# Router logits as eight more columns of the output projection: a macaron block (expert feed-forward, attention, expert feed-forward) on one core

## The chip, the cores and the metric

The kernel runs as one program on 1 of the 8 cores of one Trainium2 chip. The time is the device time of one launch in microseconds (us), taken over several runs; beside it there is one profiled execution, in which the span goes from the first to the last instruction. A core has five engines that run at their own pace and meet only at semaphores: PE (TensorE, matrix products; its weight loads are shown as PEld), DVE (VectorE), ACT (ScalarE), POOL (GpSimd) and SP (SyncE, which here only issues DMAs).

## The reference

The input x is 16 sequences of 256 tokens of 128 numbers, so 4096 tokens. Three layers follow one another, each on the layer-normalised x:

```
x = x + 0.5 * ffn(layernorm(x))      # first half
x = x + attention(layernorm(x))
x = x + 0.5 * ffn(layernorm(x))      # second half, same weights as the first
```

`ffn` is itself an attention followed by a mixture of experts. Its attention runs over the 16 sequences, for each of the 256 positions apart, which makes a causal softmax over 16 steps:

```
ln1 = _ln(hidden, ln1_weight, ln1_bias)
qkv = (ln1 @ qkv_weight.T).reshape(S, B, 8, 4 * 8)      # per group of heads: 2 q, 1 k, 1 v of 8
attn_out = softmax(causal(q @ k / sqrt(8))) @ v          # 16 heads, k and v shared by two
h = hidden + attn_out @ proj_weight.T
x2 = _ln(h, ln2_weight, ln2_bias)                        # 4096 x 128
probs = softmax(x2 @ router_weight)                      # 8 experts, top 2 of them
out = h + sum over the two chosen experts of p * (gelu(x2 @ w1[e]) @ w2[e])
```

Each expert takes at most 1280 tokens, in the order of the tokens. The two chosen experts of a token come from the eight logits x2 @ router_weight, and the weights of the two from the difference of the two largest.

## The kernel before, in words

Tokens stand in SBUF in 32 tiles of 128 (`NT` = 32), two tiles to each of the 16 steps s of the sequence axis (`HALVES` = 2). The program is: a first block that loads and prepares weights (from L213), `ffn_half(0)`, the attention layer (`attention_half`), `ffn_half(1)`. One `ffn_half` has two blocks.

**Projection block (L348 to L424).** Over 8 groups of 4 tiles: DVE normalises X into `stageZ` (L362), PE transposes it (L388), ACT scales and shifts it by the first norm's weight and bias into `stageT` (L410), PE multiplies by `WqT`, `WkT` (L395, L396) and `WvT` (L399), ACT keeps the residual H2 (L416) and q (L419), DVE keeps k (L369) and V (L372).

**Routing block (L1043 on).** Loops of S + 2 = 18 steps i are written out, one for each engine, in the order in which that engine is to work; each engine meets the others at counted semaphores only, and whatever stands behind a waiting instruction waits too. In step i DVE makes the products q·k for s = i (`qk_product`, L506), subtracts the maximum for s = i - 1 (`centre`), multiplies probabilities by V for s = i - 3 in two halves (`pv_product`, L531) and divides by the sum for s = i - 2 (`normalise`). PE sums the products over a head (`reduce_heads`, L594), turns them (`to_columns`, L607), sums the V products by transposed accumulation (`sum_pv`, L616) and projects (`project`, L625, with the residual added by a product with the identity, L627). `pv_product` waits for the `sum_pv` of the half before (`pv_used`), so DVE stands still when PE is late there.

Into this loop the choice of experts is woven for five batches of tiles, `BATCH` (L443): 12, 8, 4, 4 and 4 tiles. For each batch: `statistics` and `factors` of the second norm (DVE, L542 to L553), `normalised` (ACT, Z2 = normalised h, L727), `route` (PE: transpose of Z2, L637, and the product with the router weight, L645, with the scaled copy `scale_z2` on ACT between them, L710), `choose` (DVE: largest and second logit with their experts, L472 to L482), `rank` (PE, L658 to L664: places in the experts' queues), `keep_rows` (ACT, L721), `find_places` (DVE, L488 to L491), and then POOL scatters every tile of Z2 twice to the queue in DRAM (L699), 64 scatters in all. Where in the loop each stands is fixed by these lines:

```
NORM, CHOOSE, RANK = (10, 14, 16), (11, 15, 17), (12, 16)
```

and, for the rest, by the lines behind the loops (L573 to L583, L682 to L690, L786 to L798). When all scatters have landed, the experts begin (`load_chunk` waits for `scattered`, L829): PE is then busy for the rest of the half.

## Time and profile before

| | us |
|---|---|
| median of 3 runs (lowest, highest) | 1155.87 (1154.6, 1156.15) |
| the profiled execution, its own time | 1159.24 |
| its span | 1157.5 |
| PE, DVE, ACT, POOL busy | 874.9, 804.2, 410.8, 457.4 |
| mean granted clock of TensorE | 0.861 of full |

The page cuts the span in 40 slices of 28.9 us; a digit is the busy share in tenths:

```profile
PE   2877768529999904769999999597686752999990
DVE  5689698625555676868888888468969861555574
PEclk9978777759999966859999999898877775999996
```

The slices read like this: the first block and the projection of the first half (to 52 us), its routing (52 to 248), its experts (249 to 430), the attention layer (to 746), and the same again for the second half: projection (747 to 780), routing (780.6 to 973.9), experts and the final sum (975 to 1157). In the two routing stretches DVE has the high digits and PE the lower ones, in the experts it is the other way round.

### The profile page before, as it was taken

How to read it: one execution, taken by the hardware profiler on the slowest of the kernel's cores; microseconds unless marked ns; L12 is line 12 of the kernel's file. 1: busy time of each engine (PE TensorE's matmuls, PEld its weight loads, DVE VectorE, ACT ScalarE, POOL GpSimd, SP SyncE). 2: the span in 40 equal slices, each digit the busy share in tenths (PEclk: the TensorE clock that was granted, in tenths of full speed). 3: DMA queues.
4: the chain of work that ended last, by engine and by line, in shares of the span. 5: the costliest groups of instructions: out<-in, count | busy, mean ns of one | idle time of the engine just before them, and what ended most of it. 6: DMA issues, size and time to landing. Idle time of an engine off the chain costs nothing. (4 is left out here: it accounts for less than half of the span.)

```text
span 1157.5 us, 22789 instructions
## 1 busy us (share of the span) xinstructions
PE 874.9 (76%) x6923; PEld 686.1 (59%) x6923; DVE 804.2 (69%) x2423; ACT 410.8 (35%) x772; POOL 457.4 (40%) x500
## 2 busy tenths in 40 slices
PE   2877768529999904769999999597686752999990
PEld 1544546429999902446666666364364652999990
DVE  5689698625555676868888888468969861555574
ACT  1734232212222202525555555474433221222220
POOL 1000287644555580424333333200018765455551
PEclk9978777759999966859999999898877775999996
DMA  8997001013332240632211110000001101323226
GB/s 146 172 240 195 9 31 56 29 43 85 90 86 65 70 145 17 178 106 59 58 56 56 56 56 30 2 1 1 1 8 34 50 20 47 84 84 80 67 70 218
DMA packets 116881, 83.95 MB, mean 73 GB/s; under 512 B 18286, under 2 KB 106070, under 8 KB 115280
## 3 DMA queue, kind: packets, MB, share of 16 engines
q1 hardware_dynamic: 98400, 66.08, 22.6%
q0 software_dynamic: 9216, 12.40, 3.4%
q10 hardware_dynamic: 9200, 4.66, 1.5%
q8 instruction: 34, 0.56, 0.2%
q14 instruction: 31, 0.25, 0.1%
HBM read 42.74 MB, written 46.73 MB: 77 GB/s over the span
## 5 line engine op out<-in xcount | busy, mean ns | idle before, releaser
L699 POOL DMA_INDIRECT queue<-Z,put_at x128 | 169.1, 1321 | 308.7 <-DVE put_at L491 272.7
L967 POOL DMA_INDIRECT answers<-prodQ,answer_at x160 | 156.5, 978 | 169.6 <-DVE prodQ L940 124.2
L899 ACT ACTIVATE prodQ<-pair 128x1024 f32<-128x1024 f32 x80 | 81.9, 1024 | 251.7 <-PE pair L861 251.7
L861 PE MATMUL pair<-prodQ 128*128 128x256 f32 x640 | 157.1, 390 | 2.8 <-DVE prodQ L908 2.1
L1151 DVE TENSOR_REDUCE kT<-bank 128x3 f32<-128x384 f32 x256 | 134.8, 552 | 31.7 <-PE bank L1143 24.2
L871 PE MATMUL bank<-prodQ 128*128 128x128 f32 x1280 | 155.8, 275 | 0.0
L871 PEld LDWEIGHTS bank<-prodQ 128*128 128x128 f32 x1280 | 149.5, 192 | 0.1
L1385 POOL TENSOR_SCALAR_AFFINE_SELECT prodV<-prodV 128x512 f32<-128x512 f32 x128 | 81.8, 639 | 142.0 <-ACT prodV L1510 141.8
L908 DVE TENSOR_SCALAR prodQ<-bank,lnp 128x256 f32<-128x256 f32 x80 | 43.5, 544 | 128.9 <-PE bank L850 128.9
L861 PEld LDWEIGHTS pair<-prodQ 128*128 128x128 f32 x640 | 118.7, 196 | 17.8 <-DVE prodQ L908 2.1
L1510 ACT ACTIVATE prodV<-pair 128x768 f32<-128x768 f32 x128 | 103.5, 811 | 57.2 <-PE pair L1412 57.0
L531 DVE TENSOR_TENSOR prodV<-sc,V 128x128 f32<-128x128 f32 (+15 forms) x64 | 82.1, 1286 | 19.9 <-PE pair L616 19.7
L594 PE MATMUL bank<-prodQ,select 128*32 128x512 f32 x288 | 65.0, 795 | 36.8 <-DVE prodQ L506 36.7
L616 PE MATMUL pair<-ident,prodV 128*128 128x128 f32 x544 | 85.6, 313 | 7.4 <-DVE prodV L531 7.1
L1138 PE MATMUL bank<-causal,identb 128*128 128x256 bf16 x256 | 74.2, 290 | 15.3 <-DVE kT L1151 13.5
L616 PEld LDWEIGHTS pair<-ident,prodV 128*128 128x128 f32 x544 | 75.1, 166 | 12.3 <-DVE prodV L531 10.1
L506 DVE TENSOR_TENSOR prodQ<-qT,kT 128x512 f32<-128x512 f32 (+7 forms) x32 | 81.5, 2551 | 0.7 <-PEq L348 0.7
L940 DVE TENSOR_SCALAR prodQ<-bank,gates 128x128 f32<-128x128 f32 x160 | 48.7, 346 | 25.3 <-PE bank L871 22.4
L738 ACT ACTIVATE reduced<-bank 128x512 f32<-128x512 f32 (+3 forms) x48 | 28.5, 594 | 81.6 <-PE bank L594 81.6
L850 PE MATMUL bank<-ident,prodQ 128*128 128x128 f32 x160 | 31.7, 281 | 32.7 <-DMA prodQ<-queue 32.7
L1138 PEld LDWEIGHTS bank<-causal,identb 128*128 128x128 bf16 x256 | 25.2, 98 | 38.5 <-DVE kT L1151 32.5
L850 PEld LDWEIGHTS bank<-ident,prodQ 128*128 128x128 f32 x160 | 23.1, 146 | 41.3 <-DMA prodQ<-queue 32.9
(198 smaller groups left out, 1746.8 us busy)
## 6 DMA issues: line engine op xcount, KB each, us to landing
queue<-blank SPq DMA_DIRECT2D x2, 5280.0 KB, 36.3
prodQ<-queue SPq DMA_DIRECT2D x80, 132.0 KB, 2.5
answers<-blank SPq DMA_DIRECT2D x2, 4096.0 KB, 29.9
prodQ<-in_L_ffn_moe_w_dram SPq DMA_DIRECT2D x32, 256.0 KB, 3.1
prodQ<-q_parts SPq DMA_DIRECT2D x33, 128.0 KB
V<-answers SPq DMA_DIRECT2D x16, 256.0 KB, 7.0
kT<-answers ACTq DMA_DIRECT2D x16, 256.0 KB, 7.9
q_parts<-kT SPq DMA_DIRECT2D x16, 192.0 KB, 2.2
```

The lines of the kernel that those rows point to most:

```text
L506: dve.tensor_tensor(prodQ[s % 2][:, 0:n, :], bcast(qT[:, s, :], 1, n), kT[:, 0:n, :], ALU.mult).then_inc(prod_ready, 1)
L531: dve.tensor_tensor(prodV[a][:, 0:n, :].rearrange("p t (h d) -> p t h d", d=HD), bcast(sc[s % 4][:, a, 0:n, :], 3, HD), V[:, a:a + 2 * s + ...
L616: ins = pe.matmul(pO[:, a * P:(a + 1) * P], prodV[a][:, t, :], ident[:, :], start=(t == 0), stop=(t == s), is_transpose=True)
L699: pool.indirect_dma_start(queue, bass.IndirectOffsetOnAxis(ap=put_at[:, j, k:k + 1], axis=0), Z2[:, j, :], None, bounds_check=E * CAP - 1, ...
L861: ins = pe.matmul(st_ps[b][:, :, :].rearrange("p a c -> p (a c)")[:, f * CH:(f + 1) * CH], w1s[u][:, f * P:(f + 1) * P], xeT[b], start=Tru ...
L871: ins = pe.matmul(py[b][:, a * P:(a + 1) * P], hidden[b][:, f, a * P:(a + 1) * P], w2s[u][:, f, :], start=(f == 0), stop=(f == FC - 1))
L899: act.activation(hidden[q % 2].rearrange("p a b -> p (a b)"), st_ps[q % 2][:, :, :].rearrange("p a c -> p (a c)"), ACT.Gelu).then_inc(h_re ...
L967: pool.indirect_dma_start(answers, bass.IndirectOffsetOnAxis(ap=answer_at[q % NCH][:, a:a + 1], axis=0), ye[q % 2][:, a * D:(a + 1) * D], ...
L1138: pe.matmul(ps[:, 0:2 * P], identb[:, :], causal[:, :], start=True, stop=False, skip_group_check=True)
L1151: dve.tensor_reduce(mx3[:, h, :], s_bank[h % 2][:, 0:3 * P].rearrange("p (c t) -> p c t", c=3), AX.X, ALU.max, negate=True).then_inc(s_max, 1)
L1385: pool.affine_select(out=diag, in_=diag, compare_op=ALU.is_ge, fill=0.0, base=0, pattern=[[0, 4], [1, P]], channel_multiplier=-1)\
L1510: act.activation(PT[pr % 4][:, :, 0:3 * P], st_ps[pr % 2][:, :, 0:3 * P], ACT.Exp, scale=SCALE).then_inc(exp_done, 1)
```

## The change

1. **Logits.** The second norm is linear in h up to a factor and a shift per token. So h @ (router weight times norm weight, with its mean over the features taken off) gives the logits before the token's factor `r0`. The change makes `WpL`, the output projection with eight more columns, and carries the same eight columns for the residual in `H2`, which gets 136 columns per tile (`HW`). For the residual the columns come from the V product, whose weight `WvL` has 64 columns for V (the eight distinct v, no longer doubled) and 8 for the logits, with a factor `rho` per token. `choose` multiplies by `r0`, adds the shift, and works on. `route`, `scale_z2` and their semaphores go.
2. **Place of the choice.** `choose` stands in the step of its statistics, on DVE behind `normalise`; `rank`, `exp_gap`, `keep_rows` and `find_places` one step earlier; `normalised` on ACT at the end of its step. Batch 2 is now ranked inside the loop. Behind the loop the products of the last step stand ahead of the statistics of batch 3, and `find_places` of batch 3 behind the factors of batch 4. POOL also waits for `z2_ready`.
3. **First norm.** Its weight is multiplied into `WqT`, `WkT`, `WvL` once, its bias is added as `bq`, `bk`, `bv`. ACT's L410 is a plain copy, and the copies of q, k and the summed attention take a bias. The heads stand in another order (the first of each pair, then the second).
4. **First block.** The weights are now made by a chain over PE, ACT and POOL instead of six copies on DVE. The attention layer's four weights are no longer loaded there on ACT's queue, but on SP's queue at the start of the first routing block.
5. **End of the projection block.** DVE makes `rho` and the eight columns of `H2` (three instructions).

```diff
-                for W, w in ((Wqa, wq), (Wka, wk), (Wva, wv)):
-                    act.dma_start(W[:, :].rearrange("f (h e) -> f h e", e=HD), ...
-                act.dma_start(Woa[:, :], wo).then_inc(loads, 16)
+                act.wait_ge(proj_loaded, 16)
+                act.activation(proj_by_r...., proj_in...., ACT.Copy).then_inc(proj_turned, 1)
+                act.wait_ge(wt_ps, 1)
+                for r in range(2):
+                    act.activation(rawQ..., src[:, :, r * HD:(r + 1) * HD], ACT.Copy)
+                ...                                   # rawK, rawV the same, then WpL[:, 0:D]
+                act.wait_ge(made_ps, 1)
+                act.activation(made[:, :], banks[1][:, 0:2 * E + 3], ACT.Copy).then_inc(made_ready, 1)
+                act.wait_ge(pair_ps, 1)
+                act.activation(WpL[:, D:HW], banks[0][:, 0:E], ACT.Copy).then_inc(pair_ready, 1)
...
+                pool.wait_ge(raw_ready, 1)
+                pool.tensor_scalar(WqT[:, :], rawQ, lnp[:, 0:1], None, ALU.mult)
+                pool.tensor_scalar(WkT[:, :], rawK, lnp[:, 0:1], None, ALU.mult)
+                pool.tensor_scalar(WvL[:, 0:VC], rawV[:, 0:VC], lnp[:, 0:1], None, ALU.mult)
+                pool.wait_ge(made_ready, 1)
+                pool.tensor_tensor(WvL[:, VC:VW], routes[:, 0:E], made[:, 0:E], ALU.subtract).then_inc(folded, 1)
...
+                    dve.tensor_tensor(rho[:, :], variances[:, 1, :], r01[:, :], ALU.mult).then_inc(coef, 1)
+                    dve.tensor_tensor(rho[:, :], rho[:, :], r0[:, :], ALU.mult).then_inc(coef, 1)
+                    dve.tensor_tensor(H2[:, :, D:HW], V1[:, :, VC:VW], bcast(rho[:, :], 2, E), ALU.mult)
...
-                            ins = pe.matmul(pv[u][:, k * P:(k + 1) * P], stageT[u][:, k * P:(k + 1) * P],
-                                            WvT[:, :], start=True, stop=True)
+                            ins = pe.matmul(pv[u][:, k * VW:(k + 1) * VW], stageT[u][:, k * P:(k + 1) * P],
+                                            WvL[:, :], start=True, stop=True)
...
-                        act.activation(stageT[u][:, :], pz[u][:, :], ACT.Identity, bias=lnp[:, 1:2],
-                                       scale=lnp[:, 0:1]).then_inc(zT_ready, 1)
+                        act.activation(stageT[u][:, :], pz[u][:, :], ACT.Copy).then_inc(zT_ready, 1)
...
-            NORM, CHOOSE, RANK = (10, 14, 16), (11, 15, 17), (12, 16)
+            NORM, RANK = (10, 14, 16), (11, 15, 17)
...
-                dve.wait_ge(lg_ps, b // 4)
-                in_psum = plog[:, 0:(b - a) * E].rearrange("p (k e) -> p k e", e=E)
+                chain(dve.tensor_tensor(lg, H2[:, a:b, D:HW], bcast(r0[:, a:b], 2, E), ALU.mult))
+                chain(dve.tensor_tensor(lg, lg, bcast(logit_shift, 1, b - a), ALU.add))
...
-                    dve.tensor_tensor(prodV[a][:, 0:n, :].rearrange("p t (h d) -> p t h d", d=HD),
-                                      bcast(sc[s % 4][:, a, 0:n, :], 3, HD),
-                                      V[:, a:a + 2 * s + 1:2, :].rearrange("p t (h d) -> p t h d", d=HD),
+                    dve.tensor_tensor(prodV[a][:, 0:n, :].rearrange("p t (r g d) -> p t r g d", r=2, d=HD),
+                                      bcast(sc[s % 4][:, a, 0:n, :].rearrange("p t (r g) -> p t r g", r=2), 4, HD),
+                                      bcast(V1[:, a:a + 2 * s + 1:2, 0:VC]
+                                            .rearrange("p t (g d) -> p t g d", d=HD), 2, 2),
...
+                pv_product(S - 1, 0)
+                pv_product(S - 1, 1)
                 statistics(BATCHES - 2)
                 factors(BATCHES - 2)
-                pv_product(S - 1, 0)
-                pv_product(S - 1, 1)
-                find_places(choice_chain, BATCHES - 3)
                 choose(choice_chain, BATCHES - 2)
...
-                    due(NORM, i, route)
...
-                    due(NORM, i, normalised)
                     if 0 <= i - 1 < S:
                         exponentials(i - 1)
...
                         copy_summed(i - 3)
+                    due(NORM, i, normalised)
```

On PE, in the step that held the routing of batch 0 (L637 transposes of Z2, L645 products with the router weight; L616 sums of V products, L594 and L607 the heads' sums and their turning). Before:

```order
L616 MATMUL pair<-ident,prodV 128x128 x8
L607 MATMUL bank<-ident,reduced 128x128 x4
L607 MATMUL bank<-ident,reduced 128x64 x4
L637 MATMUL pair<-ident,Z 128x128 x4
L645 MATMUL pair<-Wr,stageT 128x8 x4
L637 MATMUL pair<-ident,Z 128x128 x4
L645 MATMUL pair<-Wr,stageT 128x8 x4
L637 MATMUL pair<-ident,Z 128x128 x4
L645 MATMUL pair<-Wr,stageT 128x8 x4
L616 MATMUL pair<-ident,prodV 128x128 x8
L594 MATMUL bank<-prodQ,select 32x512 x6
```

Between the two sums of eight tiles nothing is left but the turning; the rank of batch 0 (L698, L701 in the new numbering) comes next, and the eight columns show in the projection:

```order
L650 MATMUL bank<-prodQ,select 32x512 x6
L681 MATMUL pair<-WpL,attnT 128x136
L683 MATMUL pair<-H,ident 128x136
L681 MATMUL pair<-WpL,attnT 128x136
L683 MATMUL pair<-H,ident 128x136
L672 MATMUL pair<-ident,prodV 128x128 x9
L663 MATMUL bank<-ident,reduced 128x128 x4
L663 MATMUL bank<-ident,reduced 128x64 x4
L672 MATMUL pair<-ident,prodV 128x128 x9
```

So the sum over nine tiles, step 11's, is no longer behind the six groups of the routing.

On DVE, the end of step 10 and the start of step 11 after the change (L524 to L537 are `choose`, L562 `qk_product`, L543 to L546 `find_places`, L587 `pv_product`):

```order
L587 TENSOR_TENSOR prodV<-sc,V 128x1024
L576 TENSOR_REDUCE den<-sc 128x32
L578 RECIPROCAL den<-den 128x32
L579 TENSOR_TENSOR sc<-sc,den 128x2x144
L524 TENSOR_TENSOR logits<-H,factors 128x96
L525 TENSOR_TENSOR logits<-logits,made 128x96
L529 TENSOR_REDUCE top<-logits 128x12
...
L537 TENSOR_TENSOR gaps<-top 128x12
L562 TENSOR_TENSOR prodQ<-qT,kT 128x3072
L543 TENSOR_TENSOR picked_rows<-picks,rows_of 128x192
L545 TENSOR_REDUCE place<-picked_rows 128x24
L546 CAST put_at<-place 128x24
```

Before, the same end of the choice stood one product later, and the places behind the product of 3584 columns:

```order
L523 TENSOR_TENSOR sc<-sc,den 128x2x160
L472 TENSOR_REDUCE top<-pair 128x12
...
L482 TENSOR_TENSOR gaps<-top 128x12
L506 TENSOR_TENSOR prodQ<-qT,kT 128x3584
L488 TENSOR_TENSOR picked_rows<-picks,rows_of 128x192
L490 TENSOR_REDUCE place<-picked_rows 128x24
L491 CAST put_at<-place 128x24
```

The choice moved by one step, with two instructions more at its head and without a wait for a matmul.

## Rows read from the trace of the kernel before

**Rows 1.** Who DVE waited for, 780 to 975: us, times, longest.
```profile
DVE prodV L531 <- PE pair L616: 9.1, 3, 8.1
DVE stats L542 <- ACT H L743: 5.4, 1, 5.4
DVE picked_rows L488 <- ACT rows_of L721: 3.5, 2, 2.2
```
**Rows 2.** The same, 52 to 250.
```profile
DVE prodV L531 <- PE pair L616: 10.6, 4, 8.1
DVE top L472 <- PE pair L645: 5.7, 2, 5.0
DVE stats L542 <- ACT H L743: 4.5, 1, 4.5
DVE picked_rows L488 <- ACT rows_of L721: 2.7, 2, 1.4
```
**Rows 3.** Timeline, POOL's scatters: start, us, engine, what, [idle before, releaser].
```profile
862.93 1.35 POOL L699 DMA_INDIRECT queue<-Z,put_at  x1 [123.32 <-DVE put_at L491]
...
953.68 0.98 POOL L699 DMA_INDIRECT queue<-Z,put_at  x1 [2.79 <-DVE put_at L491]
...
972.94 0.98 POOL L699 DMA_INDIRECT queue<-Z,put_at  x1 [0.30 <-issue]
```
**Rows 4.** Timeline, second half, DVE and PE from step 11 to the start of step 12.
```profile
837.33 3.35 DVE L506 TENSOR_TENSOR prodQ<-qT,kT 128x3072 f32<-128x3072 f32 x1
...
840.10 1.88 PE L645 MATMUL pair<-Wr,stageT 128*128 128x8 f32 x8 [3.91 <-ACT stageT L710]
...
841.82 1.09 PE L637 MATMUL pair<-ident,Z 128*128 128x128 f32 x4
...
851.26 1.36 DVE L531 TENSOR_TENSOR prodV<-sc,V 128x1152 f32<-128x1152 f32 x1 [8.09 <-PE pair L616]
...
854.05 0.25 DVE L472 TENSOR_REDUCE top<-pair 128x12 f32<-128x96 f32 x1
...
857.24 3.89 DVE L506 TENSOR_TENSOR prodQ<-qT,kT 128x3584 f32<-128x3584 f32 x1
```
**Rows 5.** First block: DVE's waits to 20 us, then the timeline.
```profile
DVE stats L287 <- DMA X<-in_L_attn_x_dram: 7.9, 4, 5.5
...
15.76 0.69 PE L278 MATMUL bank<-ident,prodV 128*128 128x128 f32 x2 [15.76 <-DMA Woa<-in_L_attn_wo_dram]
...
18.38 0.29 DVE L294 COPY WqT<-bank 128x128 f32<-128x128 f32 x1
...
19.11 0.28 DVE L299 COPY WpT<-bank 128x128 f32<-128x128 f32 x1
...
22.73 1.28 ACT L410 ACT_TABLE_LOAD   x1 [22.73 <-PE bank L388]
```
**Rows 6.** Projection: timeline, busy PE, PEld, DVE, ACT of four groups, copies by form.
```profile
28.59 1.91 PE L399 MATMUL bank<-WvT,stageT 128*128 128x128 f32 x8
...
30.30 0.64 PE L388 MATMUL bank<-ident,stageZ 128*128 128x128 f32 x4
...
779.61 0.69 DVE L372 COPY V<-bank 128x512 f32<-128x512 f32 x1 [0.20 <-PE bank L399]
...
33.38:45.57 12.19, 12.19 (x67) 8.37 (x65) 9.82 (x25) 11.18 (x25) 0.00 (x0) 1.00 1.24 205
...
L738 ACT ACTIVATE reduced<-bank 128x512 f32<-128x512 f32 x12 | 7.2, 598 | 28.0 <-PE bank L594 28.0
L710 ACT ACTIVATE stageT<-pair,lnp 128x512 f32<-128x512 f32 x8 | 6.2, 776 | 11.3 <-PE pair L637 11.2
```
**Rows 7.** Heads' sums of step 13: timeline; busy times, then granted clock.
```profile
871.61 3.64 PE L594 MATMUL bank<-prodQ,select 128*32 128x512 f32 x14 [4.12 <-DVE prodQ L506]
...
871.60:875.20 3.60, 3.59 (x15) 0.61 (x15) 3.57 (x4) 0.60 (x1) 2.99 (x3) 0.50 0.13 42
```
**Rows 8.** DVE's products with V, all 64, from the page.
```profile
L531 DVE TENSOR_TENSOR prodV<-sc,V 128x128 f32<-128x128 f32 (+15 forms) x64 | 82.1, 1286 | 19.9 <-PE pair L616 19.7
```

More of the change, by code:

```diff
@@ L145, in macaron_kernel @@
         WqD, WkD = (sb(n, [P, P]) for n in ("WqD", "WkD"))
[L146 removed]
+        WqT, WkT = (sb(n, [P, P]) for n in ("WqT", "WkT"))
+        WvL, WpL = sb("WvL", [P, VW]), sb("WpL", [P, HW])
+        made = sb("made", [P, 2 * E + 3])
+        bq, bk, bv = (made[:, 2 * E + i:2 * E + i + 1] for i in range(3))
+        logit_shift = made[:, E:2 * E]
+        rho = sb("rho", [P, NT])
         Wqa, Wka, Wva, Woa = (sb(n, [P, P]) for n in ("Wqa", "Wka", "Wva", "Woa"))
@@ L278, in _ @@
                     pe.transpose(banks[0][:, i * P:(i + 1) * P], qkv_in[i], ident[:, :])
-                pe.transpose(banks[0][:, 2 * P:3 * P], proj_in, ident[:, :]).then_inc(wt_ps, 1)
+                pe.wait_ge(proj_turned, 1)
+                pe.transpose(banks[0][:, 2 * P:3 * P], proj_by_r, ident[:, :]).then_inc(wt_ps, 1)
+                pe.wait_ge(routes_ready, 1)
+                pe.wait_ge(consts, 4)
+                pe.matmul(banks[1][:, 0:2 * E], average, routes, start=True, stop=True)
+                pe.wait_ge(raw_ready, 1)
+                for i, W in enumerate((rawQ, rawK, rawV)):
+                    ins = pe.matmul(banks[1][:, 2 * E + i:2 * E + i + 1], W, lnp[:, 1:2], start=True, stop=True)
+                ins.then_inc(made_ps, 1)
+                pe.wait_ge(folded, 1)
+                pe.matmul(banks[0][:, 0:E], proj_by_r, WvL[:, VC:VW], start=True, stop=True).then_inc(pair_ps, 1)
             @block.vector
@@ L682, in route_tensor @@
                 project(S - 2)
-                rank(BATCHES - 3)
-                route(BATCHES - 2)
                 sum_pv(S - 1, 0)
@@ L704, in route_scalar @@
             def route_scalar(act):
-                def scale_z2(m):
-                    for g in range(BATCH[m][0] // 4, BATCH[m][1] // 4):
-                        act.wait_ge(z2T_ps, g + 1)
-                        if g >= 2:
-                            act.wait_ge(lg_ps, g - 1)
-                        act.activation(stageT[g % 2][:, :], pz2, ACT.Identity, bias=lnp[:, 3:4],
-                                       scale=lnp[:, 2:3]).then_inc(z2T_ready, 1)
                 def exp_gap(m):
@@ L726, in normalised @@
                     for j in range(*BATCH[m]):
-                        ins = act.activation(Z2[:, j, 0:D], H2[:, j, :], ACT.Identity, bias=shift2[:, j:j + 1],
+                        ins = act.activation(Z2[:, j, 0:D], H2[:, j, 0:D], ACT.Identity, bias=shift2[:, j:j + 1],
                                              scale=r0[:, j:j + 1])
-                        if j % 4 == 3:
-                            ins.then_inc(z2_ready, 1)
+                    ins.then_inc(z2_ready, 1)
                 def copy_reduced(s):
@@ L767, in copy_summed @@
                         act.wait_ge(y_ps, s - 1)
-                    act.activation(attnT[s % 2][:, :], pO[:, 0:B], ACT.Copy).then_inc(o_sb, 1)
+                    act.activation(attnT[s % 2][:, :], pO[:, 0:B], ACT.Identity, bias=bv).then_inc(o_sb, 1)
                 for i in range(S + 2):
```

141 lines of the change are left out of this document (72 added, 69 removed).

## The prediction

> **What bounds the kernel now.** I read the page's busy lines in 40 slices first: in both routing stretches DVE has the high digits, in the experts PE. Then the chain of waits: in the second half it runs through DVE's products and, around 833 to 851 us, through ACT's copies and PE's routing of batch 0, and it ends in POOL's scatters before the experts take over. Then the waits of DVE and the timeline of the two ends.
>
> The routing stretch ends when the 64th scatter has landed. At its end POOL works without a pause: from 953.68, released by DVE's `put_at` of batch 3, to the last scatter at 972.94 are 15 intervals, so 1.284 us each [rows 3]. Batches 3 and 4 are 16 scatters, 20.5 us from the moment batch 3 has its places. So the experts' start follows one time: when DVE finishes `find_places` for batch 3. Everything DVE does before that is in its program order, so what the change takes off or adds on DVE up to there moves the rest of the half.
>
> **DVE's waits up to that point, second half.** It waited 9.1 us for PE's V sums, 8.1 of them once, at step 11 behind the three groups of `route` [rows 1, 4]; 5.4 us for the last projection before the statistics of batch 4; 2.2 us for the ranks of batch 1 [rows 1]; and 0.6 us for the logits of batch 3 (5.7 less the 5.0 of batch 4, which comes later; the row shown is the first half's [rows 2]). Sum 17.3. What is late next once they go:
> - Step 11: PE has only its sum over eight tiles between the turning and step 11, and DVE's next V product finds it done. The whole 8.1 goes. The smaller V waits of later steps, 1.0, go with `route` of batches 1 and 2.
> - Batch 1's ranks: PE no longer has `route` ahead of them, and a product over 4096 columns lies between choice and places. Goes.
> - Batch 4's statistics: behind the last V product DVE now has statistics, factors and choice of batch 3, some 6.5 us. PE needs for its last sum, ACT's copy, the projection and ACT's second copy about as much if its clock is low (16 tiles at 0.215 us, the low pace of a pass worked out below, are 3.4, the projection's 8 passes 1.7, two copies with their hand-over 1.2: 6.3). I take the wait as gone; up to 2 us of it may stay.
>
> **What is added on DVE there.** `choose` has two more instructions. Its 12 instructions of batch 0 took 857.24 - 854.05 = 3.19 us, 0.27 each [rows 4]; the smaller batches cost no more. Four batches up to the point: 8 x 0.27 = 2.1, I take 2.0. A new wait: `find_places` of batch 2 now stands in step 17, which has no q·k product ahead of it, right behind the choice. The way from choice over `rank` and `keep_rows` and back cost DVE 3.5 - 2.2 = 1.3 us for the last batch [rows 1]. I take 1.1. Behind it are queued the V products of step 14, nothing of another engine is late by it. Of the batch's scatters none are: POOL is still at batch 1.
>
> Second half: -17.3 + 2.0 + 1.1 = -14.2. First half: V waits 10.6, of which I count 9.1 as in the second half and leave 1.5 as waits of early or slow steps, 4.5, 1.4 and 0.6 [rows 2]; -15.6 + 3.1 = -12.5. Together **-26.7 us**.
>
> Does POOL keep up? Its first scatter depended on `find_places` of batch 0. That comes one step sooner: the 854.05 - 837.33 = 16.7 us of step 11 go from before it, the q·k product ahead of it is 3.35 instead of 3.89 [rows 4], the choice has 0.6 more. So POOL starts 16.7 us earlier. Even with the same 111 us from its first scatter to its last, stretches and pauses included [rows 3], it would end 16.7 us earlier, more than DVE gains. It doesn't take over as the bound unless its scatters get 2.5 us longer than before. ACT's 12 copies of Z2 (4.7 us) now stand behind its step and end about with the choice of batch 0; the new wait for `z2_ready` is covered by `find_places`.
>
> PE's 24 transposes and products per half for the routing and ACT's eight copies of 0.776 go too; they lie on the path only where DVE waited, so they aren't counted again. The eight columns cost PE four matmuls x 8 columns per step, under 0.1 us, beside DVE's work; DVE's V product reads 64 columns twice instead of 128 once, the same number of elements. I take it at its old duration.
>
> **Projection, both halves.** In four groups, 12.19 us or 3.05 each, PE was busy 12.19, ACT 11.18 [rows 6]: PE paces. The V products fall from 128 to 72 columns. What that is worth: at the low pace 8 passes of 128 columns took 30.30 - 28.59 = 1.71 us [rows 6], and 8 passes with only 8 columns took 841.82 - 840.10 = 1.72 us [rows 4]. Both have a 128x128 weight load for each pass, and the load sets the pace. So the narrower V products save nothing: 0. If the columns counted, a group would shrink by at most ACT's slack, (12.19 - 11.18) / 4 = 0.25, in 16 groups 4.0 us; that end is kept. ACT's L410 loses its scale (0.776 to 0.598 for a plain copy of the same size) and q's copy gains a bias (the reverse) [rows 6]: only the first group's L410 is on the path, -0.2.
>
> The Trainium skill, "TensorE: Matmul & The Clock Gate", section "Back-to-back issue gap", has for an isolated matmul a gap that falls with its columns, and says that in a stream of weight loads and matmuls both set the spacing. By the first form the V group would be shorter by 56 of 128 columns and the sum up to 4.0 us lower; by the second it stays. The two rows of this trace side with the second.
>
> At the block's end DVE has three more instructions, two of 32 columns and one of 256: by an estimate from the 0.27 us for 96 columns [rows 4], 0.22 + 0.22 + 0.44 with their waits, and the last V copy is 288 instead of 512 columns of 0.69 us [rows 6], -0.23. **+0.65 each half, +1.3.** Nothing hides them, the barrier follows.
>
> **First block.** DVE's copies from 18.38 to 19.39 go (-1.0). DVE also waited 7.9 - 5.5 = 2.4 us for later pieces of X [rows 5], while the attention weights loaded in 32-byte runs on the other queue. These loads move to SP's queue in the routing block, where their consumers come 400 us later, ahead only of clears that nobody waits for soon. At best all 2.4 goes: -3.4. But the new chain then ends the block: weights landed (before, 15.76, behind the attention weights; now some 12 to 13), transposes, seven ACT copies, PE, ACT, POOL, PE, ACT, nine hand-overs of which each step costs 0.2 to 0.9, about 4.5 us: 16.5 to 17.5 against 19.39. I take **-2.0**, bounds -3.4 and +1. ACT's table load of 1.28 us stood behind the first transposes [rows 5]; ACT's first instruction is now in the first block, waiting for nothing urgent: **-1.3**.
>
> **Sum** against the profiled execution: -26.7 - 0.2 + 1.3 - 2.0 - 1.3 = -28.9. Its own time 1159.24 becomes 1130.3. That execution is 3.4 above the median of the runs, 1155.87; so I predict **1127**.
>
> **Rivals.**
> - *PE at its low clock becomes the bound of steps 12 to 15.* The 14 heads' products of step 13 took 3.64 us at a granted clock of 0.50 [rows 7]. At that pace, 0.215 a pass, step 13 is 3.6 for these, 1.7 for the projection, 2 x 11 x 0.215 = 4.7 for both V sums and 1.7 for the turning, 11.7 in all, against some 10 us of DVE. With the clock low for all of a step DVE would wait 1.7 us. Less work for PE could mean a low clock more often. Against it: the row is such a step, and DVE had no wait in it. Price: 2 us in each of three steps, two halves, +12: 1139. Chance 0.14.
> - *The first block's new chain is later than DVE's copies were.* Its five engines hand over nine times; POOL's three scalings of 128 columns have no row. At 1 us each, the block ends at 19.5, and -2.0 becomes 0 to +1: 1129 to 1130. Chance 0.12.
> - *The V products shorten the projection*, as above: 1123. Chance 0.07.
> - *Slower.* The V product's new pattern (64 columns read twice, a step of zero in the middle) runs at a lower rate on DVE. All 64 took 82.1 us [rows 8] and lie on the path that sets the batch's places. From products 28.9 / 82.1 = 35% longer on, the change loses; at half rate it is 1127 + 82 = 1209. Against it: the other operand is already read with a step of zero, and 1152 columns in 1.36 us is near one element a cycle. Chance 0.04.
> - *The change doesn't do what it says*: the wait of step 11 stays because something else holds PE's V sums. Then 16 of the 27 us are lost, 1143. The order shows nothing there; 0.03.
>
> My own case keeps 0.60. About 0.2% (2.3 us) is what a measurement of this kernel can tell from no change. Faster 0.94, same 0.02, slower 0.04. The range takes in the better first block (-1.4), the shorter projection (-4), the waits that may stay (2 at each tail) and most of the low-clock case: 1120 to 1138.
>
> **What would show it.** DVE's wait of 8.1 before L587 is gone, and so is the 5.4 before the statistics of batch 4; the first scatter of the second half stands some 66 us behind the start of its routing instead of 82; the last 16 scatters still run without a pause. The projection still takes 3.05 us a group. DVE starts the first projection near 17.5. It would be wrong if L587 is longer than L531 for the same columns, if POOL starts batch 3 right behind batch 2, or if PE's V sums are waited for in steps 12 to 16.

## The result and the profile after

The changed kernel takes 1126.68 us (median of four runs, 1124.99 to 1127.38) against 1155.23 (1154.06 to 1156.15) of the kernel before: ratio 0.9751, 95% interval 0.9734 to 0.9768, so 28.5 us less. The forecast of 1127 with its range of 1120 to 1138 held. Two of its terms did not: half 2's routing gave 11.1 us instead of 14.2, and the projection of half 1 gave 2.1 instead of 0.8. That the sum still came within 0.3 us of the median is in part luck: half 1's routing (0.8 more than put) and the two projections (1.3 and 0.5 more) made up for most of the 3.1 that half 2's routing missed.

The profiled execution of the changed kernel took 1126.66 us (span 1124.9), that of before 1159.24 (span 1157.5). Between them, stage by stage ("last scatter" is its start):

| stage (profiled, us) | before | after | difference | forecast |
|---|---|---|---|---|
| start to first DVE instruction of the first projection | 19.91 | 17.86 | -2.05 | -2.0 |
| projection, half 1 | 32.53 | 30.41 | -2.1 | -0.8 |
| routing start to last scatter, half 1 | 194.59 | 181.32 | -13.3 | -12.5 |
| last scatter to half 2's projection (experts, attention) | 503.8 | 499.4 | -4.4 | 0 |
| projection, half 2 | 29.84 | 29.86 | 0 | +0.5 |
| routing start to last scatter, half 2 | 192.31 | 181.20 | -11.1 | -14.2 |
| last scatter to the end | 184.6 | 184.9 | +0.3 | 0 |

The -4.4 in experts and attention is no part of the change. That stretch was 499.0 to 500.6 us in eleven of the twelve runs below, and in those two that are the kernel before with a small edit it was 500.1 and 499.4; so the 503.8 belongs to that one execution of before, which was 3.4 us above its median. The twelfth (e7, 502.7) was also profiled in an execution above its median.

The waits of DVE from the projection's end to the last scatter of half 2, of the changed kernel (waited for: us in total, times, longest):

```profile
DVE mx L568 <- ACT sc L786: 5.4, 3, 3.0
DVE picked_rows L543 <- ACT rows_of L747: 2.6, 2, 1.3
DVE prodV L587 <- PE pair L672: 0.4, 1, 0.4
```

Beside [rows 1] the 9.1 us before the V products are down to 0.4, and the 5.4 us before the statistics of batch 4 have no line at all. Two waits for ranks are left, 1.3 each: the last batch's, as before, and the new one of batch 2, forecast as 1.1. The first line is one that I had left out: the maxima wait for scores in the first steps. The kernel before has it too, in the same half:

```profile
DVE mx L512 <- ACT sc L761: 2.5, 2, 2.0
```

It comes back below. In half 1 the V products' waits fell from 10.6 to 0.8, where I had left 1.5:

```profile
DVE prodV L587 <- PE pair L672: 0.8, 1, 0.8
```

POOL's scatters of half 2 (start, duration, and in brackets the idle time before): the first one of all, the last of batch 2, the first of batch 3, and the last.

```profile
827.48 1.22 POOL L733 DMA_INDIRECT queue<-Z,put_at  x1 [109.70 <-DVE put_at L546]
...
914.30 0.98 POOL L733 DMA_INDIRECT queue<-Z,put_at  x1 [0.31 <-issue]
920.78 0.98 POOL L733 DMA_INDIRECT queue<-Z,put_at  x1 [5.51 <-DVE put_at L546]
...
940.02 0.98 POOL L733 DMA_INDIRECT queue<-Z,put_at  x1 [0.30 <-issue]
```

Routing begins at 758.82, so the first scatter stands 68.7 us behind it (forecast 66, before 82.3). Batch 3 starts 5.51 us after POOL had gone idle, released by DVE's places: DVE still sets the end. The 15 intervals from 920.78 to 940.02 are 1.283 us each, as in [rows 3]. The 64 V products have kept their duration in the new pattern:

```profile
L587 DVE TENSOR_TENSOR prodV<-sc,V 128x128 f32<-128x128 f32 (+15 forms) x64 | 82.1, 1286 | 1.6 <-PE pair L672 1.3
```

That is the 82.1 of [rows 8]. The choice of batch 0 runs from 818.54 to the next q·k product:

```profile
818.54 0.25 DVE L524 TENSOR_TENSOR logits<-H,factors 128x96 f32<-128x96 f32 x1
818.83 0.26 DVE L525 TENSOR_TENSOR logits<-logits,made 128x96 f32<-128x96 f32 x1
...
822.33 3.36 DVE L562 TENSOR_TENSOR prodQ<-qT,kT 128x3072 f32<-128x3072 f32 x1
```

3.79 us for 14 instructions, 0.27 each: +0.6 against [rows 4], as put.

**Where half 2 lost 3 us.** The q·k product of step 10 started 42.9 us behind the routing's start in the kernel before and 45.9 in the changed one, though little was edited in steps 0 to 9: a narrower view of V, 136 columns in the projection and the residual, and a bias in ACT's copy of the summed attention. The windows of the first 16 us of half 2's routing (busy time of each engine, then the granted clock), of before:

```profile
780.63:788.63 8.00, 4.61 (x22) 1.57 (x24) 5.37 (x13) 2.94 (x11) 0.00 (x0) 0.97 0.00 1
788.63:796.63 8.00, 7.72 (x35) 3.42 (x34) 7.32 (x17) 3.17 (x11) 0.00 (x0) 0.60 0.00 0
```

and of the changed kernel:

```profile
758.82:766.82 8.00, 5.90 (x16) 1.55 (x16) 3.29 (x8) 1.87 (x7) 0.00 (x0) 0.53 0.00 1
766.82:774.82 8.00, 7.00 (x25) 1.87 (x21) 6.97 (x19) 2.65 (x9) 0.00 (x0) 0.50 0.01 2
```

0.50 is the lower of TensorE's two levels, 1.2 GHz, and 1.00 the higher, 2.4 GHz. The changed kernel has the low one from the routing's first microsecond. In the first 8 us PE ran 16 matmuls in 5.90 us where it ran 22 in 4.61, and DVE worked 3.29 us instead of 5.37: steps 0 to 3 are a round trip through PE and ACT, with too little work on DVE to cover it. Half 1 had the low clock there in both kernels (q·k of step 10 at +45.6 and +46.0). Without what changed up to step 10 (+0.4 and +3.0), the halves gained 13.7 and 14.1 us of routing; in half 2 the clock took 3.0 back.

My first reason for it: at the block's boundary PE is idle for 2.33 us instead of 1.80, because DVE has three more instructions there (L435, L437, L440), and the pause brings the clock down. The experiments took that reason apart. They also clear the small edits in these steps: half 2 of e3, which has them all, had the low clock in nearly the same place as the kernel before (see its windows below) and its q·k of step 10 at +42.8 against +42.9.

### The profile page after: what moved, and what is told of

It is laid out like the page before. It is cut to its first block and busy times, and to the rows that moved or that the text cites. A ratio compares the mean times of both kernels' runs of the same rounds, so it can differ in the third digit from the quotient of the medians.

```text
span 1124.9 us, 22418 instructions
## 1 busy us (share of the span) xinstructions
PE 840.7 (75%) x6741; PEld 651.2 (58%) x6741; DVE 805.9 (72%) x2443; ACT 402.2 (36%) x766; POOL 458.7 (41%) x507
## 5 line engine op out<-in xcount | busy, mean ns | idle before, releaser
L650 PE MATMUL bank<-prodQ,select 128*32 128x512 f32 x288 | 72.1, 866 | 45.4 <-DVE prodQ L562 45.4
L672 PE MATMUL pair<-ident,prodV 128*128 128x128 f32 x544 | 81.8, 303 | 24.5 <-DVE prodV L587 24.5
L672 PEld LDWEIGHTS pair<-ident,prodV 128*128 128x128 f32 x544 | 70.6, 157 | 31.0 <-DVE prodV L587 30.4
L587 DVE TENSOR_TENSOR prodV<-sc,V 128x128 f32<-128x128 f32 (+15 forms) x64 | 82.1, 1286 | 1.6 <-PE pair L672 1.3
L562 DVE TENSOR_TENSOR prodQ<-qT,kT 128x512 f32<-128x512 f32 (+7 forms) x32 | 81.5, 2552 | 0.6 <-PEq L401 0.6
L763 ACT ACTIVATE reduced<-bank 128x512 f32<-128x512 f32 (+3 forms) x48 | 28.5, 594 | 95.7 <-PE bank L650 95.7
L870 PEld LDWEIGHTS bank<-ident,prodQ 128*128 128x128 f32 x160 | 23.0, 145 | 50.4 <-DMA prodQ<-queue 42.2
L650 PEld LDWEIGHTS bank<-prodQ,select 128*32 128x32 f32 x288 | 10.9, 133 | 68.0 <-DVE prodQ L562 50.2
```

Of the source, the lines that this page charges most:

```text
L562: dve.tensor_tensor(prodQ[s % 2][:, 0:n, :], bcast(qT[:, s, :], 1, n), kT[:, 0:n, :], ALU.mult).then_inc(prod_ready, 1)
L587: dve.tensor_tensor(prodV[a][:, 0:n, :].rearrange("p t (r g d) -> p t r g d", r=2, d=HD), bcast(sc[s % 4][:, a, 0:n, :].rearrange("p t (r ...
L650: ins = pe.matmul(banks[n % 2][32 * j:32 * j + 32, :], select[:, :], prodQ[s % 2][:, 2 * u:2 * u + 2, :].rearrange("p t b -> p (t b)"), st ...
L672: ins = pe.matmul(pO[:, a * P:(a + 1) * P], prodV[a][:, t, :], ident[:, :], start=(t == 0), stop=(t == s), is_transpose=True)
```

## Experiments

Each was timed beside the kernel before on its own chip; differences below are between medians, and each trace is one execution. The changed kernel without edit measured 1126.7 and, on another chip, 1125.6 (e9).

### e1: only the loads of the attention's weights later

```
 before, first block:
-    for W, w in ((Wqa, wq), (Wka, wk), (Wva, wv)): act.dma_start(...)
-    act.dma_start(Woa[:, :], wo)
 routing block, half 1:
+    load_attention_weights(sp)
```

> The kernel before with one part of the change alone: the loads of the attention's weights stand on SP's queue in the routing block of the first half, and nothing else moves (DVE keeps its six copies of weights, ACT its table load in the projection). Mine: these loads had slowed the pieces of X by 7.9 - 5.5 = 2.4 us, so DVE's waits for X fall by about 2 and the first projection's first DVE instruction comes 2.0 to 2.4 us earlier; the time is 1153.2, ratio 0.998. Rival 1: DVE's copies wait for PE's transposes, which then come late, and nothing is won. Rival 2: in the changed kernel the copies that left DVE gave all of the -2.05 that its first block won, and the weights' place nothing; then this run is within 0.3 us of before.

Measured 1154.18 against 1154.83, ratio 0.9982 (0.9959 to 1.0006): the time alone doesn't tell it from nothing. The trace does. DVE's waits in the first block:

```profile
DVE stats L291 <- DMA X<-in_L_attn_x_dram: 6.3, 4, 5.4
```

7.9 in [rows 5], and the first projection begins at 18.31 instead of 19.91: -1.6, less than the 2.0 to 2.4 that I put. DVE's six copies of weights are still there and wait for nothing. Rival 2 falls too: of the -2.05 in the changed kernel the weights' place gave 1.6 and the copies that left DVE at most the other 0.5.

The trace holds one thing more, which matters below. Without any edit in the projection block or in steps 0 to 9, q·k of step 10 stood at +43.0 and +44.8 instead of the +45.6 and +42.9 of the kernel before: 2.6 us sooner in half 1, 1.9 later in half 2. Its first 8 us of half 2's routing, where the kernel before had the clock at 0.97:

```profile
771.39:779.39 8.00, 5.57 (x16) 1.28 (x16) 4.53 (x11) 2.14 (x8) 0.00 (x0) 0.69 0.00 1
```

### e12: the changed kernel with those loads back in the first block

```
 first block, ACT's queue:
     act.dma_start(Wr[:, :], router_w)
+    load_attention_weights(act)
```

> The changed kernel with the loads of the attention's weights back in the first block, on ACT's queue behind the router's weight, as before the change; the folding stays where it is. Mine: the norm parameters land 15.76 - 12.60 = 3.2 us later, PE's first transposes and with them ACT, PE and POOL of the folding too, which end the block: the first projection's first DVE instruction at 21.0 instead of 17.86, +3.2 on the kernel run beside it. Rival (the block ends with DVE's statistics, which lose about 1.6 as the kernel before showed): +1.6.

The first block did what I put, a little less: the first projection starts at 20.42 instead of 17.82 (e9), +2.6. The chain of the folding in e12:

```profile
15.16 0.69 PE L332 MATMUL bank<-ident,prodV 128*128 128x128 f32 x2 [15.16 <-DMA lnp<-in_L_attn_ln_b_dram]
...
19.77 0.18 ACT L271 ACTIVATE WpL<-bank 128x8 f32<-128x8 f32 x1 [0.98 <-PE bank L343]
20.42 0.19 DVE L433 SCALAR_TENSOR_TENSOR tiny<-mean,factors 128x32 f32<-128x32 f32 x1 [1.91 <-PEq L238]
```

The same two in the changed kernel, with the last instruction of DVE's norm and the first of the projection between and behind them:

```profile
12.60 0.69 PE L331 MATMUL bank<-ident,prodV 128*128 128x128 f32 x2 [12.60 <-DMA lnp<-in_L_attn_ln_b_dram]
...
16.71 0.23 DVE L181 SCALAR_TENSOR_TENSOR factors<-newton,factors 128x64 f32<-128x64 f32 x1
...
17.20 0.18 ACT L270 ACTIVATE WpL<-bank 128x8 f32<-128x8 f32 x1 [0.98 <-PE bank L342]
17.86 0.19 DVE L432 SCALAR_TENSOR_TENSOR tiny<-mean,factors 128x32 f32<-128x32 f32 x1 [0.92 <-PEq L238]
```

The folding chain ends the block there too, 17.38 against 16.94, by 0.4 us. With the loads ahead of it, DVE waits 1.91 us for it.

Yet the time was 1125.36 against e9's 1125.63: nothing lost. Half 2 gave it back, with its code untouched. Its first 16 us:

```profile
761.12:769.12 8.00, 4.61 (x22) 1.53 (x24) 5.37 (x13) 2.94 (x11) 0.00 (x0) 1.00 0.00 1
769.12:777.12 8.00, 5.88 (x39) 2.82 (x36) 7.76 (x19) 3.46 (x12) 0.00 (x0) 1.00 0.01 2
```

The clock didn't fall in the first 30 us, and q·k of step 10 came at +42.1 instead of +45.9. So the code of the routing and of the boundary, which is the same in both, doesn't by itself bring the fall about.

### e2: the old order around the choice, without route

```
-NORM, RANK = (10, 14, 16), (11, 15, 17)
+NORM, CHOOSE, RANK = (10, 14, 16), (11, 15, 17), (12, 16)
-    due(NORM, i, lambda k: choose(choice_chain, k))
+    due(CHOOSE, i, lambda k: choose(choice_chain, k))
 behind the last step, DVE:
+    statistics(3); factors(3)
     pv_product(15, 0); pv_product(15, 1)
-    statistics(3); factors(3)
+    find_places(2)
     choose(3); statistics(4)
 behind the last step, PE: rank(2) again; ACT: exp_gap(2), keep_rows(2) again,
 and normalised(3) ahead of the last two copies
```

> The changed kernel with the old order around the choice: it stands a step later (11, 15, 17), places in 12 and 16 and behind the last V products, the statistics of batch 3 again ahead of the last V products. PE's and ACT's route stays out. It tells what the route's absence gives and what the order gives. Mine (the two waits, 8.1 and 5.4, came from PE's route work, the order adds the cover of batch 4's statistics): DVE's wait ahead of the V product of step 11 stays gone, the statistics of batch 4 wait 1 to 2.5 us again, the extra wait of places of batch 2 (1.28) goes, batch 1's ranks are waited for by up to 1 us. Per half 0 to +2: 1127 to 1131. Rival 1: the order carries most of it, the waits come back (8.1 and 5.4 in each half): 1150. Rival 2: POOL, which starts some 10 us later, becomes the bound, as it paused only 5.0 and 5.5 us in the changed kernel: then POOL shows no pause between batch 0 and 3 and the time is above 1131.

1130.22, +3.5 to +4.6 on the changed kernel; my case, though with more left of the wait than I put. DVE's waits in half 2:

```profile
DVE stats L599 <- ACT H L770: 3.3, 1, 3.3
DVE picked_rows L543 <- ACT rows_of L749: 2.8, 2, 1.5
DVE prodV L587 <- PE pair L673: 0.4, 1, 0.4
```

The 8.1 us stay gone without any reordering: they were the route work of PE, with ACT's copies between. Of the 5.4 before the last statistics 3.3 are back (1.8 in half 1): here the order matters, as only the choice of batch 3, and no longer its statistics and factors, lies on DVE between the last V product and that wait (what of it is due to the places of `rank(2)` on PE and `normalised(3)` on ACT, which moved back too, is not separated). From the routing's start to the last scatter it takes 184.5 and 185.0 us against 181.3 and 181.2, 7.0 more in both together; that execution was 3.2 us above e2's median. So between 3.5 us (medians) and 7 (traces) of the 28.5 are the order's; the rest stands without it.

### e3: the eight columns of H2 later

```
 projection block, DVE:
-    rho = variances * r01; rho = rho * r0; H2[:, :, D:HW] = V1[:, :, VC:VW] * rho
 routing, DVE, step 1 behind the q.k product (PE's first project waits for it):
+    the same three instructions
```

> The changed kernel with its three DVE instructions at the end of the projection block (rho twice, the eight columns of H2) moved into step 1 of the routing, where DVE waits for scores. Mine: they stood uncovered ahead of the barrier, 0.65 us and some hand-over in each half: -1.3 to -1.8, 1125. The clock theory: the longer idle time of PE at the block's boundary (2.33 against about 1.9 us before) is why the clock was at its low level from 759.6 to 776 in half 2 of the changed kernel where it was high in the kernel before, and this cost 3 us of steps 0 to 9; then it comes back high and the run is at 1122, with the first q.k step 10 of half 2 at +43 us behind the start of routing instead of +45.9. Against it: half 1 had the low clock there in both kernels.

1118.77, -7.9: more than either theory put. In the trace it is three things. The boundary, from the start of the last V copy to the first q·k product, goes from 1.54 to 0.79 us: 1.5 for both halves, DVE's own price. Routing up to the last scatter gets 2.5 and 3.3 us shorter, of which 2.4 and 3.1 lie before step 10. And the projections start 0.3 and 0.8 us faster, which no edit explains. Its windows in half 2:

```profile
754.93:762.93 8.00, 4.61 (x22) 1.57 (x24) 6.08 (x16) 2.94 (x11) 0.00 (x0) 0.95 0.00 1
762.93:770.93 8.00, 7.72 (x38) 3.33 (x34) 7.41 (x17) 3.34 (x11) 0.00 (x0) 0.62 0.00 0
```

That fitted the theory of the boundary: shorter pause, clock back. It took e5, e7, e8 and e12 to see that it proves nothing about it.

### e5: PE's pause at the boundary filled; e6: the kernel before with a longer boundary

```
 e5, the changed kernel, PE, behind its last V product of the projection block:
+    16 transposes of stageZ
 e6, the kernel before, DVE, ahead of the barrier of the projection block:
+    three copies of 96 columns, each waiting for the one before
```

> The changed kernel, and PE alone gets more to do: behind its last V product of the projection block 16 transposes of old tiles (128 columns, about 0.11 us each at the high clock, 1.7 in all), whose results nobody reads; they lie inside PE's idle time of 2.33 us while DVE copies V and makes the eight columns. DVE's and ACT's programs stay. The clock theory: the fall of the clock early in the routing comes later by this, and then some of the 3 us of steps 0 to 9 come back; q.k of step 10 in half 2 at +43 to +45 behind the routing's start instead of +45.9, in half 1 instead of +46.0; time 1121 to 1125. Rival (what the late columns won was DVE's own 0.7 us in each half and chance): time 1126.7 and q.k 10 at +45.9.

> The kernel before with three more small DVE instructions (96 columns each, one behind the other) ahead of the barrier of its projection block, as the changed kernel has there; nothing else. DVE's own price: 3 x 0.27 = 0.8 us in each half, +1.6. The clock theory: PE's idle time over the boundary grows from 1.9 to about 2.7 us, the clock falls at once in half 2 also, and q.k of step 10 comes at +45.9 instead of +42.9; +4.6 in all: 1159.5. Rival (the boundary's length has no part in it): +1.6, 1156.5. In half 1 the profiled run of before had the low clock already, so nothing more is expected there by either.

e5: 1123.21, inside what the clock theory put, with q·k of step 10 at +44.8 and +43.9. PE's pause is down to 1.04 us, though the passes hold DVE's boundary up, from 1.54 to 2.00 us:

```profile
758.24 1.05 PE L653 MATMUL bank<-prodQ,select 128*32 128x512 f32 x2 [1.04 <-DVE prodQ L565]
```

e6: 1157.35 against 1154.70, ratio 1.0025 (1.0015 to 1.0034): +2.65, between the two cases. Its boundary grew from 1.02 to 1.96 us, so +1.9 is DVE's own and 0.8 is left; q·k of step 10 at +45.8 and +44.7. The later q·k in half 2 looks like the clock theory, but e1 had it at +44.8 there with the boundary as it was (1.02 us). Neither e5 nor e6 settles it, and the next run is against it.

### e8: V products at 128 columns again

```
-    pe.matmul(pv[u][:, k * VW:(k + 1) * VW], stageT[u][:, k * P:(k + 1) * P], WvL[:, :], ...)
+    pe.matmul(pv[u][:, k * P:(k + 1) * P], ...)        # WvL has 56 zero columns more
```

> The changed kernel with its V products at 128 columns again (56 columns of the weight are zero and nobody reads them); DVE's copy of V stays 288 columns. Mine: the weight load sets the pace of these passes, so their width is worth nothing: a group 3.00 to 3.05 us as in the changed kernel, time within 1.5 us of 1126.7. Rival (columns count): a group longer by up to 0.25 us, 16 groups, +4: 1130.7.

It measured 1123.54, 2.1 to 3.1 us *less* than the changed kernel, which neither case allows for. The period of a group (DVE's V copies in the steady part of half 2's projection), e8 first:

```profile
740.93 0.46 DVE L427 COPY V<-bank 128x288 f32 x1
...
743.98 0.46 DVE L427 COPY V<-bank 128x288 f32 x1
```

3.05 us; and the changed kernel:

```profile
742.79 0.46 DVE L426 COPY V<-bank 128x288 f32 x1
...
745.79 0.46 DVE L426 COPY V<-bank 128x288 f32 x1
```

3.00 us. So 56 of 128 columns are worth 0.05 us a group, 0.27 over the seven periods of a half, of the 0.25 us a group that the upper end had. The 2 to 3 us are the clock again: e8 has PE's pause of the changed kernel at the boundary, and its q·k of step 10 comes at +44.8 and +43.9, as in e5, whose pause was filled. Its pause and its windows in half 2:

```profile
757.90 1.04 PE L651 MATMUL bank<-prodQ,select 128*32 128x512 f32 x2 [2.33 <-DVE prodQ L563]
```

```profile
757.15:765.15 8.00, 4.61 (x22) 1.57 (x24) 5.36 (x13) 2.94 (x11) 0.00 (x0) 0.94 0.00 1
765.15:773.15 8.00, 7.71 (x29) 3.86 (x26) 6.73 (x16) 2.75 (x8) 0.00 (x0) 0.50 0.01 2
```

Filling the pause (e5) and widening a product that ends before it (e8) did the same. And e7 below, with DVE's boundary at 0.78 us in both halves, the shortest of all, had the low clock in half 1 from 1.9 us behind the start on, with q·k of step 10 at +45.7:

```profile
47.57:55.57 8.00, 5.90 (x16) 1.50 (x16) 4.82 (x14) 1.86 (x7) 0.00 (x0) 0.62 0.69 94
```

The theory that the length of the pause decides where the clock falls doesn't hold.

### e9: the changed kernel again; e10: PE kept busy through the first steps

```
 e10, the changed kernel, PE:
+    16 transposes at the end of the projection block
+    6 transposes at the head of the routing
     reduce_heads(i)
+    if i < 6: 4 transposes of ident into a bank nobody reads
```

> The changed kernel once more, unchanged, beside the three others of this set. Two earlier runs (PE filled at the block's end, 1123.2; V products at 128 columns, 1123.5) had the same place of the clock's fall in both halves (q.k of step 10 at +44.8 and +43.9), though only one of them touched PE's idle time. If where the clock falls is settled by the code, this one shows the low clock at the head of both routing stretches again, q.k 10 at +46.0 and +45.9, time 1126 to 1127. If it shifts by chip or by small shifts of time, the fall comes elsewhere and the time is near 1123.5; then the 3 us of steps 0 to 9 are not owed to this or that edit.

> The changed kernel with idle work on PE alone, so that its pauses close: 16 transposes at the end of the projection block, 6 at the head of the routing, and 4 behind the heads' products of each of steps 0 to 5, into a bank that nobody reads (each about 0.11 us at the high clock; PE waits 0.68 us there for ACT's copy). It measures what the low clock costs in steps 0 to 9. Mine: the clock stays high, q.k 10 comes at +42 to +42.8 in both halves instead of +46.0 and +45.9, time 3.2 us less for each half: 1120. Rival 1: the clock falls nevertheless, the extra passes then stand in the way at 0.22 us each, and the time is 1127 or more. Rival 2: DVE's waits in steps 0 to 4 don't come from PE's clock: q.k 10 stays near +46 with a high clock.

e9, on another chip than the first runs: 1125.63, and q·k of step 10 at +45.9 in both halves, as before (+46.0 and +45.9). e10: 1118.63, 7.0 less, with q·k of step 10 at +42.1 and +42.2. Its windows:

```profile
755.13:763.13 8.00, 7.12 (x40) 3.38 (x42) 5.34 (x13) 2.94 (x11) 0.00 (x0) 1.00 0.00 1
763.13:771.13 8.00, 6.70 (x47) 3.57 (x44) 7.76 (x19) 3.44 (x12) 0.00 (x0) 1.00 0.00 0
```

This is the price of the low clock by itself: PE's useful work is the same, DVE's and ACT's programs are the same, only the pauses are closed, the clock is 1.00 for the first 30 us, and the halves are 3.8 and 3.7 us shorter up to step 10. DVE's wait for scores falls:

```profile
DVE mx L571 <- ACT sc L796: 2.5, 2, 2.0
```

from 5.4 to 2.5. The boundaries take a part back, as the 16 passes hold them up a little: the projection to the routing's start is 0.55 us longer in each half than in e9. The two profiled executions differ by 6.5 us, the medians by 7.0.

### e4: places sooner; e7: with e3; e11: with e3 and PE kept busy

```
 step 17, DVE:
-    find_places(2) at the head of the step
+    find_places(2) behind both V products of the step
 behind the last step, DVE:
     statistics(4)
+    find_places(3)
     factors(4)
-    find_places(3)
```

> The changed kernel with find_places moved twice: batch 2's from the head of step 17 behind both V products of that step, and batch 3's from behind the factors of batch 4 to between its statistics and its factors. Mine (DVE up to batch 3's places sets the end): batch 2's wait of 1.28 goes; batch 3's places are written at 917.7 instead of 920.0 (choice ends 915.7, ranks 1.3 behind it, 0.65 of its own); -3.6 in each half, -7.2: 1119.5, and POOL's last 16 scatters still run without a pause since batch 4's places come at +7.3 us, ahead of the 10.2 us of batch 3's scatters. Rival (POOL is the bound already): POOL's pause ahead of batch 3, 5.5 us, is not there for DVE but for something else, and the time stays at 1126.7.

> The changed kernel with both edits of the earlier runs: the eight columns of H2 and rho in step 1 of the routing (that alone 1118.8, -7.9), and places of batch 2 and 3 sooner (alone 1117.5, -9.2, of which 1.2 in the profile of steps 0 to 9 of half 1 and 1.3 of its projection were the clock and not the edit). If both act on their own: -7.9 - 7.0 = 1111.8. Rival: POOL becomes the bound once DVE is 7 us sooner; then the pause ahead of batch 3 (5.5 us in the changed kernel) is gone and the time stays above 1114.

> The changed kernel with the columns of H2 later, places of batches 2 and 3 sooner (together 1111.5) and the idle work on PE of the run before. Mine: in the run without idle work q.k 10 stood at +45.7 and +42.8; at the high clock both would be at 42.8 or less, so 1108.5, and DVE still sets the end. Rival: idle passes cost as much as they bring, 1111.5 or more.

e4: 1117.53, -9.2 against the 7.2 I put. In half 2, where the clock was as in the changed kernel, the last scatter comes 177.66 us behind the routing's start instead of 181.20, -3.54 for 3.6 forecast; the rest is the clock in half 1. Its places and its scatters of batch 3:

```profile
909.72 0.23 DVE L543 TENSOR_TENSOR picked_rows<-picks,rows_of 128x64 f32<-128x64 bf16 x1 [0.45 <-ACT rows_of L749]
...
911.20 0.98 POOL L735 DMA_INDIRECT queue<-Z,put_at  x1 [1.98 <-DVE put_at L546]
```

POOL's pause ahead of batch 3 shrinks from 5.51 to 1.98 us and is still DVE's, so DVE's program order up to batch 3's places set the end of the routing: take 3.5 us off the way to it (1.28 of wait, the rest by passing the factors) and the half gets 3.5 us shorter.

e7: 1111.46 (ratio 0.9622, 0.9608 to 0.9636), as put (1111.8). It beats both kernels: 15.2 us under the changed one. e11: 1112.02 against the 1108.5 that I put, no gain over e7, so its rival held. The passes kept the clock at 1.00 for the first 30 us (q·k of step 10 at +42.2 twice, the last scatter at +173.7 and +173.6 against +177.2 and +174.2 in e7's profile), but with the columns out of the boundary nothing covers the 16 passes there any more: the projection takes 0.8 and 1.6 us longer than in e7. I didn't try fewer of them.

## Why the forecast held, and where it did not

- **PE's route work was what DVE waited for at step 11 (8.1) and, in part, before the last statistics (5.4).** Shown by e2, where the old order stands and the route work is gone: the first wait doesn't come back, the second comes back by 1.8 and 3.3.
- **DVE up to `find_places` of batch 3 sets the routing's end; POOL doesn't take over.** Shown by e4, us for us, with 2 us of pause left.
- **Two more instructions per choice and a new wait of 1.1.** Measured 0.27 an instruction and 1.28.
- **Half 2, -14.2: missed by 3.1.** The step that failed is one that no sentence spoke out: that steps 0 to 9 take as long after as before. I subtracted waits of [rows 1] and left out the one for scores, as if it were fixed. It is 2.5 us at the high clock and 5.4 at the low one (e10). Before had the high clock at the head of half 2 and the changed kernel the low one; with q·k of step 10 taken out, the halves gained 13.7 and 14.1. I did have a rival on the low clock, but for steps 12 to 15, where PE was never late; the place was wrong, not the kind.
- **Projection, V columns: 0 put, 0.27 a half measured** (e8 against the changed kernel). The sum took two rows at the low pace (1.71 and 1.72 us for eight passes), where the columns made no difference, for a stretch at the high one. The Trainium skill, "TensorE: Matmul & The Clock Gate", section "Back-to-back issue gap", has weight loads and matmuls set the spacing together in a stream, and the trace agrees nearly: 56 columns fewer saved 0.006 us a pass.
- **Half 1's routing: -12.5 put, -13.3 measured**, and 13.7 without steps 0 to 9: of the V products' waits 9.8 us went and not the 9.1 that I counted.
- **Projection's end: +0.65 put, +0.52 measured** (1.02 to 1.54 us in half 2). In half 1 the head (to the first V copy) gave 2.4 instead of the 1.4 of table load and L410; the other 1.0 has no edit behind it. The same head in half 2, which holds no table load, took 6.9 to 8.1 us among all these kernels, and there the traces show it going with the moment at which the clock rises: 4.7 us into the projection in e3, whose head took 7.0, 6.5 in the changed kernel (7.8) and 6.6 in the kernel before (8.1). So I take the 1.0 of half 1 for the same; no run isolates it.
- **First block -2.0: -2.05.** The right size from partly wrong shares: the X waits gave 1.6 of the 2.4, and the folding ended the block at 17.4, inside the 16.5 to 17.5 put.

What stays open is why the clock falls where it does. Of the kernels with one and the same code in steps 0 to 9, the changed one and e9 had it at about the routing's first microsecond in both halves, e8 and e5 some 3 us behind the start in half 1 and 7 in half 2, e12 not at all in the first 30 us of half 2. What it costs follows how long the clock is low at the head of the routing: about 17 us of it go with q·k of step 10 at +45.9 (changed kernel, half 2), 10 with +43.9 (e8, half 2), 7 with +42.8 (e3, half 2), and none in the first 30 us with +42.1 (e12, half 2). The Trainium skill, "TensorE: Matmul & The Clock Gate", section "What's actually happening", says the throttled state is the default and activity releases it, judged in a frame of time that runs on by itself. By that the same pauses may or may not bring the clock down, depending on where they fall in the frame, and a small shift ahead of them can decide it. It would fit e1, e5, e8 and e12. Against it stands e9, which on another chip repeated the changed kernel's q·k of step 10 to 0.1 us in both halves; no run here shows the frame.

## What to carry to other kernels

When work is taken off an engine that others wait for, ask for each wait removed what is late next, and follow one time, here the places of batch 3, through the program order; e4 shows that this time can then be moved for its own sake. Look also at the stages that aren't edited: where two engines hand over to and fro with little to cover it, TensorE's granted clock is worth microseconds (3.8 and 3.7 in the two halves here), and it moves with shifts elsewhere, so that an edit which gains 2 or 3 us has to be read in the trace and not in the time alone. Put instructions that end a block into the next block's first wait: three small ones cost 0.75 us in each half ahead of the barrier (e3), and behind it nothing that shows: with PE kept busy, q·k of step 10 came at +42.2 with them there (e11) as without (e10).

## What the hardware showed that I had not expected

- Though little was edited in steps 0 to 9, q·k of step 10 stood from 42.1 to 46.0 us behind the routing's start in the halves of these runs. 46 useless passes of PE in each half (e10) are worth 7 us here: more work on an engine made the kernel 0.6% faster.
- POOL's scatters of half 2's batch 2 in e4 took about 2 us each while DVE's last two V products ran, and 0.98 from then on. In the changed kernel one took 4.49 us over the rest of a q·k product, and ended 0.9 us behind it. The rows of e4, DVE's and POOL's, and then the changed kernel's, POOL's and DVE's:

```profile
897.46 4.49 DVE L587 TENSOR_TENSOR prodV<-sc,V 128x2048 f32<-128x2048 f32 x2
```

```profile
898.58 2.02 POOL L735 DMA_INDIRECT queue<-Z,put_at  x1 [0.30 <-issue]
900.91 1.90 POOL L735 DMA_INDIRECT queue<-Z,put_at  x1 [0.30 <-issue]
903.11 0.98 POOL L735 DMA_INDIRECT queue<-Z,put_at  x1 [0.30 <-issue]
```

```profile
852.07 4.49 POOL L733 DMA_INDIRECT queue<-Z,put_at  x1 [0.31 <-issue]
```

```profile
851.29 4.41 DVE L562 TENSOR_TENSOR prodQ<-qT,kT 128x4096 f32<-128x4096 f32 x1
```
